# Gate and up of a feed-forward by seven block products, with the gate's multiplication on GpSimd

**Profiler page.** The page is one execution under the profiler, slowest core; times in us unless marked ns, Lnnn a source line. Parts: engine busy times, 40 slices in busy tenths (PEclk is TensorE's granted clock), DMA queues, the critical chain, the costliest instruction groups (busy, mean ns, idle before and its releaser), DMA issues.

```text
span 290.1 us, 3784 instructions; the slowest of 8 cores (286.6 to 290.1 us)
## 1 busy us (share of the span) xinstructions
PE 260.1 (90%) x1376; PEld 112.5 (39%) x1376; DVE 171.1 (59%) x269; ACT 133.5 (46%) x206; POOL 59.1 (20%) x67
## 2 busy tenths in 40 slices
PE   0267869989997999999998998999999999999995
PEld 0246544433533232222234543444444444444442
DVE  0283788887867669856396699862525351611113
ACT  1630765435394447797677237533324252511110
POOL 1001100009539256789500200000000000000000
PEclk9999958999999899999998899999999999999999
DMA  6999999543005648010050050764000000000003
GB/s 149 356 342 324 361 304 233 160 109 110 0 4 145 197 141 310 4 21 1 0 217 2 2 217 0 258 225 169 0 2 0 0 1 2 0 1 2 0 0 145
DMA packets 8130, 32.75 MB, mean 113 GB/s; under 512 B 1168, under 2 KB 4752, under 8 KB 6032
## 3 DMA queue, kind: packets, MB, share of 16 engines
q1 hardware_dynamic: 7536, 31.98, 34.1%
q10 hardware_dynamic: 576, 0.52, 0.7%
HBM read 27.92 MB, written 1.05 MB: 100 GB/s over the span
## 4 chain that ended last, share of the span: by engine, by line
PE 68%; DVE 5%; ACT 3%; issue 2%; POOL 1%; ACTq 0%; DVEq 0%; POOLq 0%
PE ring L484 17%; PE pair L746 14%; PE pair L484 12%; PE ring L612 5%; PE pair L583 5%; PE pair L635 4%; PE pair L581 4%; PE pair L620 3%; POOL x2T L419 1%; PE ring L703 1%; PE pair L703 1%; DVE attn_area L1247 1%; DVE x2T L1377 1%; PE pair L504 1%; ACT probs L900 1%
## 5 line engine op out<-in xcount | busy, mean ns | idle before, releaser
L1181 DVE TENSOR_REDUCE mx<-pair 128x1 f32<-128x512 f32 x64 | 40.3, 683 | 12.0 <-PE pair L581 11.6
L746 PE MATMUL pair<-hT,attn_area 128*128 128x512 f16 x192 | 43.6, 379 | 0.0
L484 PE MATMUL pair<-nx,attn_area 128*128 128x512 f16 x168 | 37.7, 379 | 1.2 <-DVE nx L1117 0.7
L484 PE MATMUL ring<-nx,attn_area 128*128 128x512 f16 x168 | 37.4, 379 | 0.0
L900 ACT ACTIVATE probs<-pair 128x512 f32<-128x512 f32 x40 | 21.9, 604 | 13.7 <-PE pair L583 12.0
L746 PEld LDWEIGHTS pair<-hT,attn_area 128*128 128x128 f16 x192 | 18.8, 98 | 22.7
L484 PE MATMUL ring<-nx,wqkvo 128*128 128x512 f16 x96 | 23.3, 404 | 3.4 <-DVE nx L1117 2.5
L984 ACT CAST hT<-qb 128x512 f16<-128x512 f32 x16 | 9.9, 618 | 32.5 <-DVE qb L1353 31.7
L484 PEld LDWEIGHTS pair<-nx,attn_area 128*128 128x128 f16 x168 | 16.1, 98 | 21.8 <-DVE nx L1117 2.5
L484 PEld LDWEIGHTS ring<-nx,attn_area 128*128 128x128 f16 x168 | 16.4, 98 | 19.8
L581 PE MATMUL pair<-attn_area 96*128 96x512 f16 x64 | 21.6, 389 | 1.7 <-issue 1.4
(11 more groups left out here) (167 smaller groups left out, 378.3 us busy)
## 6 DMA issues: line engine op xcount, KB each, us to landing
mods_w<-in_gud SPq DMA_DIRECT2D x4, 1536.0 KB, 8.7
mods_w<-in_t SPq DMA_DIRECT2D x1, 3072.0 KB, 17.0
stage<-in_gud SPq DMA_DIRECT2D x2, 1536.0 KB, 8.0
probs<-in_gud SPq DMA_DIRECT2D x2, 1536.0 KB, 8.5
attn_area<-qhl SPq DMA_DIRECT2D x20, 128.0 KB, 2.9
probs<-in_w_proj SPq DMA_DIRECT2D x4, 512.0 KB, 8.5
mods_w<-in_t SPq DMA_DIRECT2D x1, 2048.0 KB, 18.5
attn_area<-in_wqkvo SPq DMA_DIRECT2D x2, 1024.0 KB, 22.7
```

The source lines that it names most:

```text
L484: mm = nc.tensor.matmul(ps, lhs(p, k), rhs(q, k), start=(k == 0 and p + q == 0), stop=(k == KT - 1 and (p, q) == PARTS[-1]))
L746: mm = nc.tensor.matmul(bank[m], wdn[:, f // GF % 4, p, f % GF, m * P:(m + 1) * P], hT[:, q, f % 3, :], start=(f == 0 and p + q == 0), sto ...
L1181: nc.vector.tensor_reduce(mx[:, h, t:t + 1], bank[n], AX_X, ALU.max).then_inc(bank_free[n], 1)
```

**Timings so far.**

- time, median of 3 runs: 292.27 us (291.62 to 294.45)
- the profiled execution: time: 291.92 us
- the profiled execution: span of the slowest core (core 1): 290.1 us (cores 286.6 to 290.1)
- granted TensorE clock, mean of the core: 0.971; 1.00 in every stretch from 190 to 290 us
- busy share of the span: PE, DVE, ACT, POOL: 90%, 59%, 46%, 20%
- busy from 190 to 280 us (90 us): PE, DVE, ACT, POOL: 90.00, 32.17, 27.20, 0.00 us
- chain that ended last: PE, DVE, ACT, POOL: 68%, 5%, 3%, 1%

**Reference program.**

```python
x = x + attn @ wo + bo
nx = _ada_rmsnorm(x, time_emb, w_norm2, t2_w1, t2_b1, t2_w2, t2_b2)   # [512, 512]
gate = jax.nn.gelu(nx @ w_gate, approximate=False)                    # w_gate, w_up [512, 2048]
ff = gate * (nx @ w_up) @ w_down                                      # w_down [2048, 512]
return x + ff
```

**Modification.** From the third pair on (pairs 2 to 7 of 0 to 7), the product of a pair's gate weights (and of its up weights) with the normed rows is cut into 2 x 2 blocks: two halves of the 512 input features, the pair's two tiles, two halves of the tokens. Instead of eight block products there are seven, of sums of blocks, and the four blocks of the result are sums of those. Each block product is 2 k-tiles x 3 parts of 256 columns, for gate and for up: 12 matmuls. The sums of weight blocks (four per group) and those of token blocks (four, once) are made on GpSimd in f32, and split like the others; seven VectorE additions per pair put the products together in SBUF, starting from a copy of the first product that ScalarE takes out of PSUM. The gelu reads SBUF, and GpSimd multiplies gate by up. The down product of a pair follows the gate and up products of the next.

```diff
+PAIR0 = 2
+PRODUCTS = (1, 2, 6, 7, 5, 4, 3)
+WEIGHT_OF = {1: 0, 2: 1, 4: 2, 5: 3, 6: 4, 7: 5, 3: 6}
+SUMS = ("c11", "v1", "v2", "v3", "c22", "c21", "c12")
+LOW_WITHIN = {"v1": 1, "c22": 2}
+LAST_SUM = {2: "c11", 6: "v1", 7: "v2", 5: "c22", 4: "c21", 3: "c12"}
...
-GU = turns([(u, f) for f in range(FT) for u in "gu"], 4)
+GU = turns([(u, f) for f in range(PAIR0 * GF) for u in "gu"], 4)
+HALF = S // 2
...
+        def product_bank(i, m):
+            return gu_bank[(len(PRODUCTS) * i + PRODUCTS.index(m)) % 4]
...
+            def sum_blocks(g):
+                w4 = stage[g % 4][:, 0:4 * KT * P].rearrange("p (u k n) -> p u k n", u=2, k=KT)
+                a11, a12 = w4[:, :, 0:2, 0:P], w4[:, :, 2:KT, 0:P]
+                a21, a22 = w4[:, :, 0:2, P:2 * P], w4[:, :, 2:KT, P:2 * P]
+                s1, s2, s3, s4 = (block_sums[:, :, n, :].rearrange("p u (k n) -> p u k n", k=2) for n in range(4))
+                pool.wait_ge(group_in[g % 4], 16 * (g // 4 + 1))
+                if g == PAIR0:
+                    pool.wait_ge(w_lo, 4 * KT)
+                else:
+                    pool.wait_ge(g_lo, 3 * (g - 1) + 2)
+                done = 4 * (g - PAIR0)
+                nc.gpsimd.tensor_tensor(s1, a21, a22, ALU.add).then_inc(blocks_summed, 1)
+                nc.gpsimd.tensor_tensor(s3, a11, a21, ALU.subtract).then_inc(blocks_summed, 1)
+                pool.wait_ge(blocks_summed, done + 1)
+                nc.gpsimd.tensor_tensor(s2, s1, a11, ALU.subtract).then_inc(blocks_summed, 1)
+                pool.wait_ge(blocks_summed, done + 3)
+                nc.gpsimd.tensor_tensor(s4, a12, s2, ALU.subtract).then_inc(blocks_summed, 1)
+            def token_blocks():
+                pool.wait_ge(ssq_done, 3)
+                for k in range(KT):
+                    pool.wait_ge(nx_lo, KT + k + 1)
+                    nc.gpsimd.tensor_tensor(nf[:, k, :], nx[:, 0, k, :], nx[:, 1, k, :], ALU.add).then_inc(nf_set, 1)
+                left, right = slice(0, HALF), slice(HALF, S)
+                pool.wait_ge(x2_set, KT)
+                pool.wait_ge(nf_set, KT)
+                nc.gpsimd.tensor_tensor(tf[:, 0, :, :], nf[:, 0:2, right], nf[:, 0:2, left], ALU.subtract).then_inc(t_set, 1)
+                pool.wait_ge(t_set, 1)
+                nc.gpsimd.tensor_tensor(tf[:, 1, :, :], nf[:, 2:KT, right], tf[:, 0, :, :], ALU.subtract).then_inc(t_set, 1)
+                nc.gpsimd.tensor_tensor(tf[:, 2, :, :], nf[:, 2:KT, right], nf[:, 0:2, right], ALU.subtract).then_inc(t_set, 1)
+                pool.wait_ge(t_set, 2)
+                nc.gpsimd.tensor_tensor(tf[:, 3, :, :], nf[:, 2:KT, left], tf[:, 1, :, :], ALU.subtract).then_inc(t_set, 1)
+            sum_blocks(PAIR0)
+            token_blocks()
+            def pair_gated(i, f):
+                pool.wait_ge(gelu_done, GF * (i + PAIR0) + 2 - f % 2)
+                pool.wait_ge(added, len(SUMS) * (i + 1))
+                nc.gpsimd.tensor_tensor(hf[:, f % 2, :], hf[:, f % 2, :], gact[:, f % 2, :], ALU.mult).then_inc(gated, 1)
+            sum_blocks(PAIR0 + 1)
+            for g in range(PAIR0, GROUPS):
+                if g + 2 < GROUPS:
+                    sum_blocks(g + 2)
+                pair_gated(g - PAIR0, GF * g)
+                pair_gated(g - PAIR0, GF * g + 1)
...
+            def gate_and_up(g):
+                i = g - PAIR0
+                for m in PRODUCTS:
+                    product_bank_free(i, m)
+                    if m == 1:
+                        pe.wait_ge(g_lo, 3 * g + 2)
+                    if i == 0 and m in (4, 5, 6, 7):
+                        pe.wait_ge(t_lo, {5: 1, 6: 2, 7: 3, 4: 4}[m])
+                    for u in range(2):
+                        for k in range(2):
+                            for p, q in PARTS:
+                                n = WEIGHT_OF[m]
+                                mm = nc.tensor.matmul(product_bank(i, m)[:, u * HALF:(u + 1) * HALF], wst[:, g % 2, u, p, n, k * P:(k + 1) * P],
+                                                      token_side(m, q, k), start=(k == 0 and p + q == 0), stop=(k == 1 and (p, q) == PARTS[-1]))
+                    mm.then_inc(product_made, 1)
+            for k in range(KT):
+                pe.wait_ge(nx_lo, KT + k + 1)
+                for u in "gu":
+                    gate_or_up(u, EARLY, [k])
+            pe.wait_ge(inv_copied, 1)
+            gate_or_up("g", EARLY + 1)
+            gate_or_up("u", EARLY + 1)
+            down(0)
+            down(1)
+            for g in range(PAIR0, GROUPS):
+                gate_and_up(g)
+                down(GF * (g - 1))
+                down(GF * (g - 1) + 1)
+            down(FT - 2)
+            down(FT - 1)
...
+                if c < 2 and g >= PAIR0:
...
+                    parts = block_parts(g, c)
+                    for n, (src, dst) in enumerate(parts):
+                        if n == 2:
+                            act.wait_ge(blocks_summed, 4 * (g - PAIR0 + 1))
+                        ins = nc.scalar.activation(dst[0], src, ACT.Copy, scale=W_SCALE)
+                    ins.then_inc(g_hi, 1)
+                    return
...
+            def token_high(j):
+                act.wait_ge(t_set, j + 1)
+                for k in range(4):
+                    act.wait_ge(gu_filled[k], 1)
+                nc.scalar.copy(tt[:, 0, j, :, :], tf[:, j, :, :]).then_inc(t_hi, 1)
+            def snapshot(i):
+                act.wait_ge(product_made, made(i, 1))
+                if i:
+                    act.wait_ge(added, added_at(i - 1, "v1"))
+                nc.scalar.copy(snap[0], product_bank(i, 1).rearrange("p (u s) -> p u s", u=2)).then_inc(snapped, 1)
+            def pair_gelu(i, f):
+                act.wait_ge(added, added_at(i, "c12" if f % 2 == 0 else "c21"))
+                nc.scalar.activation(gact[:, f % 2, :], gact[:, f % 2, :], ACT.Gelu, scale=UNSCALE).then_inc(gelu_done, 1)
+            for c in range(3):
+                group_high(PAIR0, c)
+            gelu(EARLY)
+            h_high(EARLY)
+            token_high(0)
+            token_high(1)
+            token_high(2)
+            token_high(3)
+            gelu(EARLY + 1)
+            h_high(EARLY + 1)
+            for g in range(PAIR0, GROUPS):
+                i, f = g - PAIR0, g * GF
+                snapshot(i)
+                if i == 0:
+                    group_high(PAIR0 + 1, 0)
+                if g + 1 < GROUPS:
+                    group_high(g + 1, 1)
+                    group_high(g + 1, 2)
+                pair_gelu(i, f + 1)
+                pair_gelu(i, f)
+                if g + 2 < GROUPS:
+                    group_high(g + 2, 0)
                 h_high(f)
-                for g, c in splits_at(f):
-                    group_high(g, c)
+                h_high(f + 1)
...
+                if c < 2 and g >= PAIR0:
+                    for src, dst in block_parts(g, c):
+                        ins = nc.vector.scalar_tensor_tensor(out=dst[1], in0=src, scalar=W_SCALE, in1=dst[0], op0=ALU.mult, op1=ALU.subtract)
+                    ins.then_inc(g_lo, 1)
+                    return
...
+            def token_low(j):
+                dve.wait_ge(t_hi, j + 1)
+                nc.vector.tensor_tensor(tt[:, 1, j, :, :], tf[:, j, :, :], tt[:, 0, j, :, :], ALU.subtract).then_inc(t_lo, 1)
+            def add_products(i, name):
+                left, right = slice(0, HALF), slice(HALF, S)
+                s1, v1, v2 = snap
+                c11, c12, c21, c22 = (qb[:, :, slot, half] for slot in range(2) for half in (left, right))
+                dst, src, m = {"c11": (c11, s1, 2), "v1": (v1, s1, 6), "v2": (v2, v1, 7), "v3": (c12, v1, 5),
+                               "c22": (c22, v2, 5), "c21": (c21, v2, 4), "c12": (c12, c12, 3)}[name]
+                if src is s1:
+                    dve.wait_ge(snapped, i + 1)
+                else:
+                    dve.wait_ge(added, added_at(i, {"v2": "v1", "v3": "v1", "c22": "v2", "c21": "v2", "c12": "v3"}[name]))
+                dve.wait_ge(product_made, made(i, m))
+                f = GF * (i + PAIR0)
+                if name == "c11":
+                    dve.wait_ge(gated, f)
+                    dve.wait_ge(h_hi, f)
+                    dve.wait_ge(h_lo, f)
+                nc.vector.tensor_tensor(dst, src, product_bank(i, m).rearrange("p (u s) -> p u s", u=2), ALU.add).then_inc(added, 1)
+            for c in range(3):
+                group_low(PAIR0, c)
+            gate_by_up(EARLY)
+            h_low(EARLY)
+            for j in range(4):
+                token_low(j)
+            gate_by_up(EARLY + 1)
+            h_low(EARLY + 1)
+            for g in range(PAIR0, GROUPS):
+                i, f = g - PAIR0, g * GF
+                for name in SUMS:
+                    add_products(i, name)
+                    if i == 0 and name == "v1":
+                        group_low(PAIR0 + 1, 0)
+                    if name in LOW_WITHIN and g + 1 < GROUPS:
```

(107 more changed lines are left out.)

**Effect.** Run time went up by 3.5%.

The changed kernel takes 303.43 us (median of 4 runs, 301.86 to 306.89), 3.5% more than the kernel before: the ratio is 1.0346, with a 95% interval of 1.0238 to 1.0454. TensorE does less and waits more.

The account below looks back on a forecast made before the run. From 190 us on, TensorE never waits, so matmul columns set the end. Six pairs saving 1.3 us each give 7.8 us; with 0.4 us charged for stalls, the forecast was 284.8 us (283.5 to 289.0).

Parts of the forecast that it names:

- A matmul of 256 columns costs half of one of 512: Gate and up matmuls of six pairs: 108 ns instead of 216 per matmul, saving 1.3 us a pair, 7.8 us in all.
- VectorE has about 11 us of work in a pair of 14.3: Beside a pair's 14.3 us of matmuls: VectorE's seven sums, two low halves and splits would take about 11 us.
- the loop through them: Block sums on GpSimd, high and low halves, sums before the next low half: 13.6 us with hand-overs, fitting barely.
- The splits of a pair: VectorE's splits within each pair, put at some 4.7 us of its about 11 us of work.
- The new work at the entry: Before the third pair: token blocks on GpSimd would end near 184 us and be needed at about 190.
- 0.4 us for stalls: An allowance of 0.4 us for stalls, charged against the expected saving.
- GpSimd at 1.73 us an operation: Likeliest way to be slower: the loop becomes 16.3 us, the kernel about 296 us; slower by over 1% had chance 0.07.

**Why the prediction was wrong.**

The prediction was 284.8 us (283.5 to 289.0), a gain of 2.6%, from fewer matmul columns; the kernel takes 303.43 us. It was wrong in direction: the change makes the kernel slower by 3.5%. The main cause: the sums and products that the change puts on GpSimd read SBUF at the same time as VectorE's splits, which have two inputs there, and the two engines then go one after the other. With each of those GpSimd operations replaced by a fill of the same length that reads nothing, and all else left in place, the kernel took 285.73 us: 16.9 us less than the changed kernel's 302.60 us (its longest execution left out), and 2.4% less than before.

- *A matmul of 256 columns costs half of one of 512, so a pair saves 1.3 us.* Right: 109 ns against 216, and the pair took 14.35 us in the run with fills (14.3 forecast, 15.5 before).
- *VectorE has about 11 us of work in a pair of 14.3, ScalarE 7, GpSimd 7.7, and the loop through them takes 13.6 us.* This is the step that failed: it let VectorE and GpSimd overlap at the prices that each has alone. VectorE's were read where GpSimd was idle, and GpSimd's 1.29 us where VectorE waited or took an input from PSUM. The splits of a pair were also put at 4.7 us, and are 2 x (1.03 + 1.22) + 1.22 = 5.7. With fills the loop did take 227.75 - 214.29 = 13.5 us, from one start of the block sums to the next, so the forecast of the loop was right where nothing clashed; how much of that is luck stays open, as the splits beside it were 1 us too short. With GpSimd reading SBUF it took 15.39 us, which is longer than the matmuls of the pair, and so the saving of a pair shrank from 1.2 us (15.5 - 14.35) to 0.2. One operation of the block sums went from 1.27 to 2.26 us, two of VectorE's splits from 1.03 to 2.17 us.
- *The new work at the entry fits before the third pair; 0.4 us for stalls.* Missed for the same reason, and this is the larger part: with fills only up to the third pair the kernel took 291.51 us, 11.1 us less than the changed one. The token blocks on GpSimd stand beside the last step of the norm, where TensorE waits for VectorE's low halves of the normed rows. From the square sums' matmuls to the third pair it took 194.53 - 164.89 = 29.64 us, against 188.19 - 164.10 = 24.09 before and 24.10 with fills. Inside the third pair came a wait of 4.2 us for the low halves of the token blocks (four in 4.62 us, against 2.49 with fills), and then 2.5 us more for 24 matmuls at about half the granted clock.
- *The strongest way to be slower was GpSimd at 1.73 us an operation: 296 us, chance 0.07.* This was the right place to look, with the wrong reading. The 1.73 us was taken for a pace of GpSimd's own, and only for its share in the loop. The sum for it does not fit either: of the six GpSimd operations of a pair only the four block sums stand in the loop as it was listed, and 13.6 + 4 x 0.44 us is 15.4, not the 16.3 that the 296 us rest on.

Two places of the trace of the kernel before bear on this: the four GpSimd sums that took 1.73 us, with their neighbours and four faster sums, and the entry, from the square sums' matmuls to the third pair:

```profile
109.30 4.97 POOL L419 TENSOR_TENSOR qb<-probs 128x512 f32<-128x512 f32 x4 [0.99 <-ACT probs L900]
...
129.94 6.77 POOL L419 TENSOR_TENSOR x2T<-probs 128x512 f32<-128x512 f32 x4
130.45 5.13 DVE L1100 SCALAR_TENSOR_TENSOR wqkvo<-stage_o,wqkvo 128x512 f16<-128x512 f32 x3
...
164.10 0.95 PE L725 MATMUL pair<-ones,osb 128*128 128x1 f32 x8
...
188.19 5.34 PE L484 MATMUL pair<-nx,attn_area 128*128 128x512 f16 x24
```

At 129.94 GpSimd needs 1.73 us a sum for as long as VectorE splits weights out of SBUF, and VectorE needs 1.71 us a split, where 512 columns otherwise took it 0.69 to 0.75. At 109.30, where VectorE mostly took maxima out of PSUM, GpSimd needed 4.97 / 4 = 1.24 us. So the trace of the kernel before already showed both engines slower where both read SBUF; the row's neighbours on the other engine were the evidence that went unread.

That the clash needs no part of the change was shown on the kernel before: 13 additions on GpSimd that nobody waits for brought it to 298.93 us, and 13 fills of the same length left it at 292.39 us, against 292.75 us without either. What was not tried is to separate, within the loop, VectorE's lengthening from GpSimd's; the trace shows both.

**What to carry to other kernels.**

Work moved to an idle GpSimd is not free for VectorE: before it is costed, look at what VectorE does in the same microseconds. Where VectorE had two inputs in SBUF and GpSimd read SBUF, the two took turns in these runs, at nearly the sum of their lengths: beside the 13 additions two splits of 0.75 us, each in turn with an addition of 1.27 us, took 3.42 us; where VectorE had an input in PSUM, or GpSimd only wrote, each kept its own length (VectorE 692 and 748 ns). The price of an operation should be read from a stretch where the other engine works as it will after the change, and a row whose mean stands out (1,726 ns among rows of about 1,270) is worth one look at its neighbours.

**What the runs showed of the hardware.**

- The two engines take turns by whole operations: a VectorE split that began during a GpSimd block sum took 2.01 us (1.22 alone), and the next GpSimd sum ended 1.14 us after that split did. The Trainium skill ("SBUF — State Buffer", section "SBUF: two separate sides") calls the shared port pair "an exclusive lock, not a bandwidth split"; the trace agrees with this.
- Thirteen GpSimd additions that no one waits for moved the end of the kernel by 6 us, since they lay beside VectorE's part of the chain.
- Changing weights under matmuls of 256 columns cost nothing that shows: 24 of them took 2.62 us, 109 ns each against 216 for 512 columns, at the full clock, each with its own weights.
- After some waits of TensorE the granted clock stood at about half, the 1.2 GHz level: 0.54 from 202.00 to 207.10 us in the changed kernel, after 4.2 us of waiting. After the wait of 1.70 us that ended at 194.53 us it stood at 1.00 (194.50 to 197.70 us).
